# Projections and values takes of a transformer's head pairs: three double steps by twos in place of six by ones

## The edit

The function that places the projections and values takes now gives a list. The four projections of the next pair are taken in double steps 0 and 3, two in each, in place of 0, 1, 3 and 4; the two values takes of a pair both come in double step 7, in place of 6 and 7. Their order among themselves is the same. The ring's table and the loops of TensorE, ScalarE and VectorE go by that list; the ring's banks follow the new order.

```diff
-def product_beside(p, d):
+def products_beside(p, d):
     if p == PAIRS - 1:
-        return None
-    if d in (0, 1, 3, 4):
-        return p + 1, ("proj", {0: 0, 1: 1, 3: 3, 4: 2}[d])
-    if d in (6, 7) and p < PAIRS - 2:
-        return p + 2 - p % 2, ("v", 2 * (p % 2) + d - 6)
-    return None
+        return []
+    if d in (0, 3):
+        return [(p + 1, ("proj", k)) for k in ((0, 1) if d == 0 else (3, 2))]
+    if d == 7 and p < PAIRS - 2:
+        return [(p + 2 - p % 2, ("v", 2 * (p % 2) + i)) for i in range(2)]
+    return []
...
-                if product_beside(p, d):
-                    take_item(b, p, product_beside(p, d)[1], RING_MAIN)
+                for _, item in products_beside(p, d):
+                    take_item(b, p, item, RING_MAIN)
...
-                        wanted = product_beside(p, d)
-                        if wanted:
-                            projection(b, wanted[0], 1 - par, wanted[1], RING[b, p, wanted[1]][0])
+                        for to, item in products_beside(p, d):
+                            projection(b, to, 1 - par, item, RING[b, p, item][0])
...
-                        wanted = product_beside(p, d)
-                        if wanted:
-                            projection(b, wanted[0], wanted[1], RING[b, p, wanted[1]][0])
+                        for to, item in products_beside(p, d):
+                            projection(b, to, item, RING[b, p, item][0])
```

## What the kernel has to compute

```python
x = x + g_msa * _attention(_modulate(_layernorm(x), sh_msa, sc_msa), W_qkv, W_out, b_out)
x = x + g_mlp * _ff(_modulate(_layernorm(x), sh_mlp, sc_mlp), W1, b1, W2, b2)
...
qkv = x @ W_qkv
q, k, v = jnp.split(qkv, 3, axis=-1)
...
attn = jnp.einsum('bqhd,bkhd->bhqk', q, k) * scale
attn = jax.nn.softmax(attn, axis=-1)
out = jnp.einsum('bhqk,bkhd->bqhd', attn, v).reshape(Bq, Tq, INNER)
return out @ W_out + b_out
```

## Where the time went without the edit

| | |
|---|---|
| median of 3 runs | 1114.65 us (1111.98 to 1115.82) |
| profiled execution: time, span | 1115.85 us, 1114.1 us |
| TensorE (PE) busy | 1085.5 us, 97% |
| weight loads (PEld) busy | 713.9 us, 64% |
| VectorE (DVE) busy | 731.5 us, 66% |
| ScalarE (ACT) busy | 732.1 us, 66% |
| GpSimd (POOL) busy | 671.4 us, 60% |
| granted TensorE clock, mean | 0.991 |

### Profiler output for the unedited kernel

One profiled execution on the slowest core, in us unless ns is written; L12 is line 12 of the kernel. 1 busy time (PEld: TensorE's weight loads), 2 busy tenths in 40 slices (PEclk: granted clock), 3 DMA queues, 4 the chain that ended last, 5 costly groups with the idle time before them and its releaser, 6 DMA issues. The chain is left out here.

```text
span 1114.1 us, 17757 instructions
## 1 busy us (share of the span) xinstructions
PE 1085.5 (97%) x6844; PEld 713.9 (64%) x6844; DVE 731.5 (66%) x1130; ACT 732.1 (66%) x864; POOL 671.4 (60%) x363
## 2 busy tenths in 40 slices
PE   7999999999999999999999999999999999999997
PEld 6656555656556654788786566565556565558986
DVE  4646656566656668876885557565666566777676
ACT  3167777777777778484255777777777777865443
POOL 2069697979787978000003977977979797900000
PEclk7999999999999999999999999999999999999999
DMA  5000100000000010201002010000000000020100
GB/s 165 20 1 12 37 21 10 1 11 11 11 1 10 11 48 1 86 1 48 1 1 85 11 39 10 11 10 2 20 4 7 11 1 1 2 80 6 39 1 39
DMA packets 22720, 24.63 MB, mean 22 GB/s; under 512 B 1478, under 2 KB 19820, under 8 KB 22636
## 3 DMA queue, kind: packets, MB, share of 16 engines
q1 hardware_dynamic: 22332, 22.95, 6.5%
q10 hardware_dynamic: 304, 0.53, 0.1%
HBM read 21.38 MB, written 2.10 MB: 21 GB/s over the span
## 5 line engine op out<-in xcount | busy, mean ns | idle before, releaser
L786 DVE TENSOR_REDUCE mpart<-ps 128x1 f32<-128x512 f32 x512 | 328.9, 684 | 207.4 <-PE ps L1385 206.8
L639 POOL TENSOR_TENSOR acc<-acc,pb 128x1024 f32<-128x1024 f32 x176 | 431.3, 2451 | 42.2 <-ACT pb L1205 22.8
L1205 ACT ACTIVATE pb<-ps 128x1024 f32<-128x1024 f32 x256 | 258.4, 1022 | 143.5 <-PE ps L1415 142.7
L1436 PE MATMUL ps<-pb,vn 128*64 128x512 f32 x1024 | 247.5, 605 | 0.9 <-ACT o_raw L1179 0.9
L1165 ACT COPY ps<-mb 128x1024 f32<-128x1024 f32 x222 | 225.8, 1017 | 18.2 <-ACT pb L1205 0.7
L1385 PE MATMUL ps<-pt 64*128 64x512 f32 x1536 | 233.6, 409 | 4.2 <-DVE mpart L786 3.7
L1385 PEld LDWEIGHTS ps<-pt 64*128 64x128 f32 x1536 | 134.1, 185 | 123.8 <-issue 86.8
L1415 PE MATMUL ps<-pt 64*128 64x512 f32 x1536 | 200.4, 391 | 3.4 <-ACT ps L1165 2.9
L1415 PEld LDWEIGHTS ps<-pt 64*128 64x128 f32 x1536 | 143.2, 184 | 46.0 <-ACT ps L1165 11.1
L508 POOL TENSOR_TENSOR rstd<-veps,nhalf 128x4 f32<-128x4 f32 x16 | 18.1, 1130 | 220.1 <-DVE veps L717 220.1
L1436 PEld LDWEIGHTS ps<-pb,vn 128*64 128x64 f32 x1024 | 62.3, 136 | 114.1 <-issue 82.2
(11 more groups left out here) (171 smaller groups left out, 1634.9 us busy)
## 6 DMA issues: line engine op xcount, KB each, us to landing
wraw<-in_L_cond_W_qkv_dram SPq DMA_DIRECT2D x32, 128.0 KB, 2.3
wvraw<-in_L_cond_W_qkv_dram SPq DMA_DIRECT2D x16, 128.0 KB, 2.2
Wof<-in_L_cond_W_out_dram SPq DMA_DIRECT2D x2, 1024.0 KB, 5.4
W1s<-in_L_cond_W_dram SPq DMA_DIRECT2D x2, 1024.0 KB, 5.0
W2s<-in_L_cond_W_dram SPq DMA_DIRECT2D x2, 1024.0 KB, 7.6
out_dram<-xs SPq DMA_DIRECT2D x4, 512.0 KB, 2.7
xs<-in_x_dram SPq DMA_DIRECT2D x4, 256.0 KB, 5.3
x_next<-in_x_dram SPq DMA_DIRECT2D x2, 512.0 KB, 5.1
```

The source lines that it names most:

```text
L639: g_.tensor_tensor(acc[:, c, :, :], other, pb[:, s % 4, :, :], ALU.add).then_inc(presum_done, 1)
L786: v.tensor_reduce(mpart[:, h * TPC + t, kc:kc + 1], ring[bank], AX.X, ALU.max).then_inc(ring_free[bank], 1)
L1205: a.activation(pb[:, s % 4, :, :], st[s % 2], ACT.Exp, scale=DH ** -0.5).then_inc(exp_done, 1)
L1436: i = mm(o_ps[h * DH:(h + 1) * DH, :], vn[p // 2 % 2][:, t, p % 2 * P + h * DH:p % 2 * P + (h + 1) * DH], pb[:, s % 4, h, :], start=(t == ...
```

## Expected

TensorE was taken to bound the pair loop. From 1114.65 us, 8 us saved on visits and about 7 us given back in waits made 1113.6 us; the forecast was 1113.5 us, range 1107 to 1119 us.

## Measured

Slower: a run takes 1.4% more time than it did.

| | before | changed |
|---|---|---|
| median | 1113.38 us (4 runs, 1111.98 to 1115.82) | 1129.38 us (4 runs, 1127.3 to 1130.16) |
| ratio to before, 95% interval | | 1.0138 (1.0113 to 1.0164): slower by 1.4% |
| profiled span | 1114.1 us | 1127.7 us |

The account below looks back on a forecast made before the run.

Parts of the forecast that it names:

- TensorE sets the pace where the change acts: Pair loop: TensorE is busy 97% of the span, the other engines at most 66%, and its waits are short.
- Joining saves TensorE forty visits among products of other shapes, 0.2 us each, 8 us: TensorE, pair loop: joining removes 28 projections' and 12 values takes' own visits, worth 40 x 0.2 = 8 us.
- The late reciprocal makes the values products of step 5 wait about 0.3 us: Step 5, 12 pairs: output copy moves 1.37 us against 1.3 us slack; TensorE waits about 0.3 us.
- ScalarE's lateness makes the negative maxima of step 7 wait 0.3 us: Step 7, 12 pairs: ScalarE, 1.3 us late, probably makes the negative maxima wait another 0.3 us.

## Review

### Why the prediction was wrong

The time was forecast at 1113.5 us within 1107 to 1119 us, as a gain of 8 us and a loss of 7 us; it was 1129.38 us against 1113.38 us. The gain was nearly right, one loss was right in kind, and the largest loss was not in the sum. (The steps named here are the eight double steps of a pair, 0 to 7.)

- **TensorE sets the pace where the change acts: right.** Every loss shows as a wait of TensorE.
- **Joining saves TensorE forty visits among products of other shapes, 0.2 us each, 8 us: nearly right.** The projections joined in steps 0 and 3 shorten steps 0 and 1 by 3.2 us and steps 3 and 4 by 2.8 us over both batches, about 0.2 us for each of 28. That a values take carries as much was an assumption and is not borne out: a joined one gave only 0.13 us (seen where nothing else waited), 1.5 us for 12. Together 7.5 us, less 0.7 us by which steps 2 and 5 grew without a wait (0.03 us each time).
- **The late reciprocal makes the values products of step 5 wait about 0.3 us: right.** The wait was 0.32 us in each of 12 pairs, and step 5 grew by 0.42 us (0.03 us of it without a wait), 5.2 us over all pairs.
- **ScalarE's lateness makes the negative maxima of step 7 wait 0.3 us: this step failed.** The negative maxima hardly waited for ScalarE (0.6 us in the whole changed kernel, all of it in pair 7, where the change does not act). What waited in steps 6 and 7 was TensorE's next maxima, for VectorE, and it took 15.7 us net, where the sum had 3.6 us (12 x 0.3) for ScalarE and nothing for VectorE. The prediction had followed the reciprocal through POOL to ScalarE, and had not added up VectorE's own step 6: two units of maxima at 1.29 us, a reduction of 0.17 us, the 128x1024 tile of negative maxima, and a reciprocal of 1.74 us, against 4.85 us of TensorE work once the values take was gone. With the tile at 0.69 us that is 5.2 us, which still cost nothing; with the tile at 1.6 to 2.8 us, as the changed kernel had it, it is 6.1 to 7.3 us.

**The main cause** is a collision of VectorE with GpSimd that the change brought about and uncovered at once. VectorE's multiplication that makes the tile of negative maxima took 0.69 us when it started in a gap between two GpSimd additions, and up to 2.79 us when it started inside one: it then ended 0.55 us behind the addition, each time. Its mean over the whole kernel rose from 1.08 us to 1.42 us. The joined projections brought this about: counted from step 3 of a pair, they moved a reciprocal, GpSimd's scaling behind it and its additions after that 1.39 us later, VectorE's maxima of step 6 only 0.23 us, so that in step 6 of pairs 1 to 6 the multiplication fell inside an addition (before, in pairs 3 and 4 alone). Pair 0, which has no such reciprocal, collided too (in the second batch it had not before), for a reason that was not found. The joined values takes uncovered it: step 6 lost 1.6 us of TensorE work, under which VectorE had been late at no cost. Steps 6 and 7 grew by 15.7 us; all eight steps together, gains included, by 15.4 us.

Of the Trainium skill, the page "SBUF — State Buffer", section "Who interferes with whom", says that a VectorE operation in a two-port mode, which `tensor_scalar` can enter, and a GpSimd operation shut each other out: the one that issues first has the ports that the two share for its whole instruction, and `tensor_reduce` takes no part in this on trn2. The traces agree on both: this multiplication (a `tensor_scalar`) took 0.69 to 2.79 us, and the next addition grew from 2.40 to 2.88 us when the multiplication had come first, while a reduction that made the same tile took 1.22 us every time.

That both halves are needed was shown by undoing either. With the values takes apart alone the kernel took 1115.23 us (ratio 1.0009), though the multiplication was still held up; with the projections apart alone 1115.98 us (1.0024), and it lost time only in pairs 3 and 4 and the first batch's pair 0, the ones whose multiplication had collided before as well. Added, these two make 4 us by their ratios; together in the changed kernel they made 15. With both joined and the multiplication replaced by that reduction, which was never held up, the kernel took 1121.03 us (1.0055). With both joined and only the reciprocal's second part taken in step 3, so that GpSimd was on time again, the tile took 0.69 us in step 6 of pairs 1 to 6, steps 6 and 7 lost 1.4 us in place of 15.7 us, and the kernel took 1110.34 us (0.9955); the same move in the kernel before gave 1112.22 us (0.9978).

Still open is pair 0, on which nothing was tried: in the first batch the multiplication of step 6 took 2.4 to 2.8 us in the kernel before and in all kernels that keep it, and in the second batch 0.69 us before but 2.25 to 2.27 us in every kernel that keeps it with joined projections, with the reciprocal moved or not. Pair 0 has 2.4 us of the 15.7 us.

### What to carry to other kernels

When work is taken out of a step, add up what every other engine has to do in that step, not only along the chain that the change moves: the work taken away may be what an engine with a long step was hiding under. And an engine with idle time to spare is not harmless when it slips: GpSimd was busy 59% of the span, but its being 1.39 us later put VectorE's work behind it. Cover for a late engine must not need what that engine holds: with both values takes moved into step 6 the kernel still took 1125.81 us, because the second of them waited for a PSUM bank that VectorE had not yet freed (9.9 us of waits).

### What the runs showed of the hardware that was not expected

The wait of VectorE for GpSimd does not show as idle time: it lies inside the multiplication's own duration, 0.69 us alone and up to 2.79 us beside an addition, and the page counts it as busy. It is found by an operation whose minimum and maximum differ at one shape (694 and 2787 ns), where its neighbours' don't (reductions of 512 elements: 621 to 694 ns). And the slower operation can be the better one: 1.22 us that did not vary took the changed kernel from 1129.38 to 1121.03 us, against 0.69 us that may be held up.
